# Float32 slots of 16 rows and row groups in both attentions of a two-layer adaLN kernel, and a last stage with eight buffers

## The chip, the cores and the metric

The kernel is one program on one core of a Trainium2 chip. The core has TensorE (PE, with its weight loads shown as PEld), VectorE (DVE), ScalarE (ACT), GpSimd (POOL) and SyncE (SP), which issues most of the DMAs. Each engine works through its own list in order, and semaphores alone tie the lists together. The metric is the device time of one execution in microseconds, the median of several.

## The reference

The input is `x` of 32 batches with 256 tokens of 128 channels in float32. Two layers follow each other. Each is

```python
mod = (silu(c) @ wmod).reshape(32, 6, 1, 128)     # sa, ca, ga, sb, cb, gb
h = layernorm(x) * (1 + ca) + sa
x = x + ga * attention(h)
h = layernorm(x) * (1 + cb) + sb
x = x + gb * experts(h)
```

Attention has 16 heads of 8 channels and a causal mask. In layer 0, q and k are divided by their root mean square and the scores go through `50*tanh(s/50)`. Layer 1 has neither, so its scores are large, and the softmax needs each row's maximum. The experts are eight, two of which are chosen for a token: in layer 0 with a capacity, one gelu and 512 hidden channels, in layer 1 with gates after the choice, a product of two projections, a second matmul with silu and biases throughout.

## The kernel before

The work runs in seven stages on one timeline: setup (constants, modulation vectors), first attention, routing, first experts, second attention, routing and experts again, and a last stage that adds the second experts' result to `x` and stores it. `x` stays in SBUF throughout.

**Attention** is a software pipeline over the 32 batches, written out by hand. In one step of the loop (`steps`, `step`) each engine calls its functions for several batches; `stage(n, work)` does `work` for the batch n ahead of the current b. So while b's scores are made, b+2's projections, b+1's queries and keys, b-1's output and b-2's second norm are under way. The order of the `stage` lines is the order on the engine.

PSUM has eight banks. Scores take banks 0 and 1 or 2 and 3 in turn, so a chunk is scored while the one before is read. Banks 4 and 5 serve the projections (`qkv_products`, L839), the transposed slots and, in layer 1, the maxima. Bank 6 takes the values (`values`, L930, L932), bank 7 the transposed output, the output projection and the router.

A chunk is 1024 columns of scores: kinds 0 and 1 are four heads with all 256 queries against the first 128 keys, kind 2 is eight heads with the second 128 queries against the second 128 keys. Six chunks (two halves of the heads) make a batch. ACT takes each through tanh and exp in layer 0 (L678, L680) and through exp alone in layer 1 (L682); POOL then sets the masked part to zero (L470).

**Precision by pieces.** The scores use 16-bit matmuls on all 128 rows. In layer 0, DVE writes q and k as a high and a low float16 part into slots of 32 columns a head (`front_slots`, L1225 to L1238), PE transposes these (L856) and DVE copies them (`front_copies`, L1268 and four 32-row copies, L1272) to places in `KT` that are zero elsewhere, so that four heads share 128 rows. In layer 1, `split` makes three bfloat16 pieces, ACT writes them twelve times a batch into slots of 64 columns (`fill_q`, `fill_k`, L640, L653), PE transposes queries and keys (L866) and DVE and ACT copy them (L1280, L1287, L667).

**The maxima** of layer 1 are scores with the queries as output rows (`max_scores`, L893), to which a matmul with a causal matrix adds -1e30 above the diagonal (L895). They come in twelve parts of one bank, in banks 4 and 5 in turn, and DVE reduces each (L1295, L1297). `fill_maxima` (L1305 to L1309) splits the negated maxima into three pieces and writes them into the query slots, PE transposes the slots again (`transposed_qm`) and ACT and DVE copy them (`copy_qm`, L660, L1316). With a slot of ones in the keys, the score matmul then subtracts the maximum by itself.

**The last stage** works in four buffers. For a batch, SP loads both chosen experts' rows (two DMAs) and the gate (a third), ACT scales four tiles (L795), DVE adds, multiplies by the gate and adds to `x` (L1535 to L1538), ACT issues the store (L800).

Of the kernel before, what the change touches and what calls it, by code (L numbers as in the profile page):

```python
# [15 lines left out]
P = 128  # L16
# [12 lines left out]
SLOT = (32, 64)  # L29
# [74 lines left out]
def adaln_kernel(nc, x, c_t, wmod, wqkv, wo, router, gate_b, exp0, exp1, out):  # L104
# [5 lines left out]
    with ExitStack() as ctx:  # L110
# [6 lines left out]
        def dram(name, shape, dt=f32):  # L117
# [18 lines left out]
        causal = sb("causal", [P, P], bf16)  # L136
        ps = ctx.enter_context(nc.psum_tensor("ps", [P, 8, 512], f32))
# [14 lines left out]
        pieces = sb("pieces", [P, 3, 512], bf16)  # L152
        ms = sb("ms", [P, 64])
        Qx = sb("Qx", [P, 2 * H * 64], bf16)
        Kx = sb("Kx", [P, 2 * H * 64], bf16)
        QT = [sb(f"QT{i}", [P, 8 * S], bf16) for i in range(2)]
        QTa = sb("QTa", [P, 8 * S], bf16)
        KT = [sb(f"KT{i}", [P, 2 * 8 * S], bf16) for i in range(2)]
# [13 lines left out]
        mxr = sb("mxr", [P, 3, 2 * H])  # L172


        iota_i = sb("iota_i", [P, 2 * NT + HI + NJ + 3 * E], i32)
# [19 lines left out]

        we = [probs_all[:, i * 1536:i * 1536 + max(W_E)] for i in range(4)]
# [3 lines left out]
              [KT[0][:, :].bitcast(f32)[:, i * 2 * D:(i + 1) * 2 * D].rearrange("p (s c) -> p s c", s=2) for i in range(8)]]  # L200
# [6 lines left out]
        yfin = [yin[0][:, :, :, :], yin[1][:, :, :, :]] + [QT[i][:, 0:8 * D].bitcast(f32).rearrange("p (k t c) -> p k t c", k=2, t=2)  # L207
                                                           for i in range(2)]
        gfin = [modG[0][:, :], modG[1][:, :], modF[0][:, 0:D], modF[1][:, 0:D]]
# [3 lines left out]

        final_dve = sem("final_dve")
        final_scaled = sem("final_scaled")
        final_used, final_in, stored = sem("final_used"), [sem(f"final_in{i}") for i in range(4)], sem("stored")
# [5 lines left out]
        for l in range(2):  # L222
            names = {}
            own = (("qk_psum", "tanh_done", "hidden_ready"),
                   ("pieces_dve", "slots_act", "tq_psum", "tk_psum", "qa_ready", "k_ready", "max_psum", "max_done", "m_ready",
                    "up_act", "z_ready", "mid_psum", "s_ready"))[l]
            for name in own + ("roots_dve", "front_dve", "front_pool", "xn_ready", "h_ready", "hT_psum", "hT_ready", "qkv_psum",
                               "qkv_ready", "slots_ready", "qk_ready", "v_ready", "score_psum", "exp_done", "masked",
# [14 lines left out]
        L[1]["combined"] = sem("combined")  # L243
        L[1]["y_in"] = [sem(f"y_in{i}") for i in range(2)]

        ROOTS = (22, 21)
        FRONT = (9, 7)
        PIECES = 4
        BACK = 2
        QK_STEPS = (5, 2)  # L250
        Q_SLOTS = ((0, 0, 3), (1, 3 * HD, 2), (2, 5 * HD, 1))
# [36 lines left out]
        def fours(eng, step):  # L288

            for p in range(4):  # L290
                step(Tile(0, p))
            with eng.Fori(1, NB // 4) as i:
                for p in range(4):
                    step(Tile(i, p))

# [8 lines left out]
        def heads(l):  # L304
            return P // SLOT[l]

        def chunk_blocks(c):

            half, kind = c // 3, c % 3
            if kind < 2:  # L310
                return [(i * S, S, half * 8 + kind * 4 + i, 0, 0) for i in range(4)]
            return [(i * P, P, half * 8 + i, 1, P) for i in range(8)]


        @block.sync
        def _(sp):
            sp.dma_start(wqkv_sb[:, :, :], wqkv.rearrange("l p n -> p l n")).then_inc(setup_dma, 16)
# [3 lines left out]
            sp.dma_start(probs[0][:, 0:1536].rearrange("p (l n) -> p l n", l=2),  # L321
                         wmod.rearrange("l p n -> p l n")).then_inc(setup_dma, 16)
            sp.dma_start(tanh[0][:, 0:2 * NB].rearrange("p (l n) -> p l n", l=2),
                         c_t.rearrange("l p n -> p l n")).then_inc(setup_dma, 16)

            sp.wait_ge(setup_dve, 12)
            for l in range(2):
                sp.dma_start(mod_dram[l * NB:(l + 1) * NB, :], probs[1][0:NB, l * 768:(l + 1) * 768]).then_inc(setup_dma, 16)
            sp.wait_ge(setup_dma, 128)
# [4 lines left out]
            for l in range(2):  # L334
# [52 lines left out]

                tiles(sp, NXG[l], w_first, w_step)
# [5 lines left out]
            def final_loads(b):  # L394
                wait(sp, final_used, b.index(1, -3))
                rows_ = y_dram[1].rearrange("(k n) c -> n k c", k=2)[ds(b.index(S), S), :, :]
                for t in range(2):
                    sp.dma_start(yfin[b.phase][:, :, t, :], rows_[t * P:(t + 1) * P, :, :]).then_inc(final_in[b.phase], 16)
                sp.dma_start(gfin[b.phase], mod_dram[ds(b.index(1, NB), 1), 5 * D:6 * D].to_broadcast([P, D])).then_inc(final_in[b.phase], 16)

            fours(sp, final_loads)
# [5 lines left out]
        def _(pool):  # L407
# [14 lines left out]
            for i in range(2):  # L422
                one(nc.gpsimd.memset(Vx[i][:, :, :, :], 0.0))
                one(nc.gpsimd.memset(KT[i][:, :].bitcast(f32), 0.0))
            one(nc.gpsimd.memset(Qx[:, :].bitcast(f32), 0.0))
            one(nc.gpsimd.memset(Kx[:, :].bitcast(f32), 0.0))
            pool.wait_ge(setup_pool, 14)
            for i in range(2):
                one(nc.gpsimd.memset(Vx[i][:, :, :, HD:HD + 1], 1.0))
# [383 lines left out]
        def _(pe):  # L813
# [7 lines left out]
            for l in range(2):  # L821
# [151 lines left out]
                def maxima(b, first, end):  # L973
                    for m in range(first, end):
                        max_scores(b, m)
# [607 lines left out]
```

## Time and profile before

| | |
|---|---|
| median of 3 runs | 2510.16 us (2509.14 to 2512.47) |
| the profiled execution | 2506.62 us |
| its span | 2504.9 us |
| granted TensorE clock, mean | 0.876 of 2.4 GHz |
| busy: PE, DVE, ACT, POOL | 1790.9, 1676.5, 1297.1, 1265.7 us |

The span is the time from the first to the last instruction; the execution lasts a little longer. Busy times are sums over stages with different limits: an engine with 67% of the span may be full in one stage and idle in the next. So the rows further down go by stretches of time.

### The profile page before, as it was taken

The numbers are of one execution on the slowest core, as the hardware profiler recorded it, in microseconds if no ns is written. First come the engines' busy times: TensorE is split into PE (matmuls) and PEld (weight loads), VectorE is DVE, ScalarE is ACT, GpSimd is POOL, SyncE is SP. The second block draws the span as 40 slices with busy tenths as digits, with TensorE's granted clock in tenths as the row PEclk, the third lists the DMA queues.
The fourth block names the chain that finished last, engine by engine and source line by source line (L and its number), as shares of the span: only waits on it lengthen the run. The fifth ranks groups of instructions, "written<-read, shape, count | busy, mean of one in ns | idle before, by whom it ended". The sixth has DMA issues, their size and how long they took to land.

```text
span 2504.9 us, 53313 instructions
## 1 busy us (share of the span) xinstructions
PE 1790.9 (71%) x15866; PEld 1357.3 (54%) x15868; DVE 1676.5 (67%) x4715; ACT 1297.1 (52%) x2219; POOL 1265.7 (51%) x1620
## 2 busy tenths in 40 slices
PE   3666676667447999847777877788777259999960
PEld 1444454445325888825555555555555138888750
DVE  6988888889792221137888888888888773333325
ACT  2877787778352222215656556565565153333325
POOL 3444444544305444355665665656653116777750
PEclk7888888888658999979999899998999659999985
DMA  1110111110004666620110110111100015665657
GB/s 49 32 29 28 34 32 28 28 32 23 15 0 142 185 188 186 175 55 23 34 32 25 34 29 26 33 29 30 31 20 17 10 58 172 189 199 190 190 139 205
DMA packets 139049, 186.38 MB, mean 74 GB/s; under 512 B 19387, under 2 KB 111807, under 8 KB 138960
## 3 DMA queue, kind: packets, MB, share of 16 engines
q1 hardware_dynamic: 112528, 145.66, 19.1%
q0 software_dynamic: 17728, 35.43, 6.2%
q10 hardware_dynamic: 8704, 4.20, 0.6%
q8 instruction: 45, 0.74, 0.1%
q14 instruction: 44, 0.36, 0.1%
HBM read 154.73 MB, written 31.39 MB: 74 GB/s over the span
## 4 chain that ended last, share of the span: by engine, by line
DVE 36%; PE 32%; issue 11%; DMA 10%; ACT 6%; POOL 3%; DVEq 1%; SPq 1%; ACTq 0%; POOLq 0%
DMA probs_all<-exp 7%; PE ps L1069 7%; PE ps L1093 5%; PE ps L893 3%; PE ps L1079 3%; DVE mxr L1295 3%; DVE KT L1272 3%; PE ps L866 3%; ACT KT L667 2%; PE ps L839 2%; DVE roots L1153 2%; ACT Kx L653 2%; PE ps L911 2%; PE ps L895 2%; DVE roots L1154 1%
## 5 line engine op out<-in xcount | busy, mean ns | idle before, releaser
L470 POOL TENSOR_SCALAR_AFFINE_SELECT probs_all<-probs_all 128x512 f32<-128x512 f32 (+1 forms) x384 | 309.3, 806 | 434.1 <-ACT probs_all L682 276.1
L1069 PE MATMUL ps<-xT,probs_all 128*128 128x256 f32 x1136 | 281.1, 391 | 42.8 <-DMA probs_all<-exp 24.0
L1491 DVE COPY xT<-ps 128x256 f32<-128x256 f32 x142 | 60.3, 425 | 306.7 <-PE ps L1057 306.7
L911 PE MATMUL ps<-QT,KT 128*128 128x256 f16 (+3 forms) x2048 | 259.4, 265 | 7.0 <-DVE KT L1272 2.9
L682 ACT ACTIVATE probs_all<-ps 128x1024 f32<-128x1024 f32 x192 | 192.7, 1021 | 124.4 <-PE ps L911 123.7
L1069 PEld LDWEIGHTS ps<-xT,probs_all 128*128 128x128 f32 x1136 | 206.6, 192 | 83.1 <-issue 37.7
L893 PE MATMUL ps<-KT,QTa 128*128 128x128 bf16 (+1 forms) x1024 | 184.3, 251 | 66.2 <-ACT KT L667 40.4
L1093 PE MATMUL ps<-probs_all,tanh 128*128 128x128 f32 x1704 | 213.8, 275 | 1.8 <-DVE yo L1507 1.2
L911 PEld LDWEIGHTS ps<-QT,KT 128*128 128x128 f16 (+1 forms) x2048 | 176.0, 106 | 66.3 <-issue 41.2
L1093 PEld LDWEIGHTS ps<-probs_all,tanh 128*128 128x128 f32 x1704 | 207.4, 192 | 6.1 <-issue 1.5
L678 ACT ACTIVATE tanh<-ps 128x1024 f32<-128x1024 f32 x192 | 195.3, 1017 | 27.1 <-PE ps L911 25.4
L680 ACT ACTIVATE probs_all<-tanh 128x1024 f32<-128x1024 f32 x192 | 203.0, 1057 | 6.0
L590 POOL DMA_INDIRECT KT<-h_dram,gat_i x142 | 138.3, 974 | 130.3 <-DVE gat_i L1484 87.4
L767 ACT ACTIVATE tanh<-ps 128x1024 f32<-128x1024 f32 x71 | 72.7, 1023 | 242.6 <-PE ps L1093 220.6
L1295 DVE TENSOR_REDUCE mxr<-ps 128x2 f32<-128x512 f32 x256 | 164.5, 684 | 26.7 <-PE ps L895 26.7
L571 POOL DMA_INDIRECT xg<-h_dram,idx x142 | 136.4, 961 | 81.2 <-POOL idx L567 56.6
L893 PEld LDWEIGHTS ps<-KT,QTa 128*128 128x128 bf16 x1024 | 97.0, 98 | 138.8 <-DVE mxr L1295 58.0
L930 PE MATMUL ps<-probs_all,Vx 128*32 128x256 f32 x2048 | 169.8, 405 | 1.8 <-POOL probs_all L470 1.7
L599 POOL DMA_INDIRECT y_dram<-yo,sca_i x142 | 143.3, 1009 | 54.2 <-issue 38.1
L895 PE MATMUL ps<-causal,identb 128*128 128x128 bf16 x1024 | 168.9, 220 | 0.0
L944 PE MATMUL ps<-identf,oT 128*128 128x128 f32 x512 | 87.7, 298 | 106.7 <-DVE LG L1347 97.8
L500 POOL DMA_INDIRECT yin<-y_dram,yidx x128 | 127.5, 996 | 57.4 <-issue 30.8
(226 smaller groups left out, 4234.6 us busy)
## 6 DMA issues: line engine op xcount, KB each, us to landing
probs_all<-exp SPq DMA_DIRECT2D x71, 707.0 KB
probs_all<-exp SPq DMA_DIRECT2D x71, 512.0 KB
modB<-mod_dram SPq DMA_DIRECT2D x64, 192.0 KB, 3.0
y_dram<-yo SPq DMA_DIRECT2D x71, 128.0 KB
modF<-mod_dram SPq DMA_DIRECT2D x64, 128.0 KB, 3.3
h_dram<-hB SPq DMA_DIRECT2D x64, 128.0 KB, 2.8
X<-x SPq DMA_DIRECT2D x32, 128.0 KB, 2.4
yin<-y_dram SPq DMA_DIRECT2D x32, 128.0 KB, 3.0
```

The lines of the kernel that those rows point to most:

```text
L470: nc.gpsimd.affine_select(out=v, in_=v, compare_op=ALU.is_ge, fill=0.0, base=0, pattern=[[0, v.shape[1]], [1, P]], channel_multiplier=-1). ...
L599: nc.gpsimd.indirect_dma_start(out=y_dram[1][:, :], out_offset=bass.IndirectOffsetOnAxis(sca_i[:, 2 * j + s_:2 * j + s_ + 1], 0), in_=yo[j ...
L678: nc.scalar.activation(tanh[c % 2][:, :], src, ACT.Tanh, scale=QK_SCALE / SOFTCAP).then_inc(q["tanh_done"], 1)
L680: nc.scalar.activation(dst, tanh[c % 2][:, :], ACT.Exp, scale=SOFTCAP).then_inc(q["exp_done"], 1)
L682: nc.scalar.activation(dst, src, ACT.Exp, scale=QK_SCALE).then_inc(q["exp_done"], 1)
L893: nc.tensor.matmul(ps[:, bank, col:col + n], QTa[:, g * S + qt * P:g * S + qt * P + P], kv[:, (i * ng + g) * S:(i * ng + g) * S + n], star ...
L895: last = nc.tensor.matmul(ps[:, bank, col + n - P:col + n], identb[:, :], causal[:, :], start=False, stop=True)
L911: last = nc.tensor.matmul(flat[:, col:col + n], kv[:, (i * ng + g) * S + kt * P:(i * ng + g) * S + kt * P + P], qv[:, g * S + q0:g * S + q ...
L930: nc.tensor.matmul(o, v, pr[:, g * 1024 + i * S:g * 1024 + (i + 1) * S], start=True, stop=False)
L1069: last = nc.tensor.matmul(o[:, f * ST:(f + 1) * ST], we[j.slot(4)][:, f * P:(f + 1) * P], xT[j.phase % 2][:, :], start=True, stop=True)
L1093: last = nc.tensor.matmul(ps[:, bank, s_ * P:(s_ + 1) * P], hid[j.phase % 2][:, h0 + f * ST + s_ * P:h0 + f * ST + (s_ + 1) * P], we[j.slo ...
L1295: ins = V.reduce_max(mxr[:, 0, H + 2 * m:H + 2 * m + 2], bank.rearrange("p (h n) -> p h n", h=2), AX.X)
```

## The change

Both attentions now compute their scores in float32, on groups of 32 rows.

- Slots are 16 columns a head (`SLOT = 16`). Sixteen heads are 256 columns, two transposes of 128 a token tile. In layer 0 only 8 of a head's rows exist: two sets of 64 rows for q and k, packed without slots in `qk2`. POOL reorders the columns of the projection weights in setup, so that heads come out in the order that the row groups need.
- The keys are no longer copied to separate places. One DVE product (L1245, L1252 of the new file) writes them two or four times, multiplied by `own_rows`, which is 1 in the rows of one head of a group and 0 in the others. A score matmul takes 32 rows, with one head's keys in them.
- In layer 0, `scores_by_rows` issues a chunk's matmuls in turn on two row groups, into two banks. Banks for scores still alternate.
- In layer 1, `four_groups` issues a score chunk of batch b on two row groups, into banks 0 and 1, and in turn with it one of six maximum chunks of batch b+1 on the other two, into banks 2 and 3. Each maximum chunk is 1024 columns and gets two causal matmuls. DVE reduces it in one instruction that negates and writes into the query slots. `split`, `fill_q`, `fill_k`, `fill_maxima` and the float16 steps of `front_slots` are gone; ACT copies the projections straight into slots (`copy_slots`).
- The last stage has eight buffers and one load a batch, since layer 1's scatter now puts a token's two rows next to each other. All gates are loaded at once, ahead of the second experts' weights. Its loops are unrolled.
- In setup the modulation inputs are loaded first.

The core of the diff (the reordering of weights, the address arithmetic of `values` and the last stage's DVE part are left out):

```diff
-SLOT = (32, 64)
+SLOT = 16
...
+                def scores_by_rows(b, c):
+                    wait(pe, q["tanh_done"], b.index(6, c - 1))
...
+                    for v in range(2 if kind < 2 else 4):
+                        for i in range(2):
+                            rows = slice(32 * (2 * half + i), 32 * (2 * half + i) + 32)
+                            if kind < 2:
+                                last = nc.tensor.matmul(ps[:, 2 * (c % 2) + i, v * S:(v + 1) * S], KTf[b.parity][rows, 2 * kind + v, 0:P],
+                                                        QTf[b.parity][rows, :], start=True, stop=True)
...
+                def four_groups(b, c, m):
+                    x = b.plus(1)
+                    scored, maximal = c is not None and b.exists(), m is not None and x.exists()
+                    if scored:
+                        wait(pe, q["exp_done"], b.index(6, c))
...
+                    if maximal:
...
+                        wait(pe, q["max_done"], x.index(6, m))
+                        half_x, kind_x = MAXIMA[m]
+                        n = 2 if kind_x < 2 else 4
+                    for v in range(4):
+                        for i in range(2):
+                            if scored and kind < 2 and v < 2:
+                                rows = slice(64 * half + 32 * i, 64 * half + 32 * i + 32)
+                                last = nc.tensor.matmul(ps[:, i, v * S:(v + 1) * S], KTf[b.parity][rows, 2 * kind + v, 0:P],
+                                                        QTm[b.parity][rows, kind * S:(kind + 1) * S], start=True, stop=True)
...
+                        for i in range(2):
+                            if maximal and kind_x < 2 and v < 2:
+                                rows = slice(64 * half_x + 32 * i, 64 * half_x + 32 * i + 32)
+                                nc.tensor.matmul(ps[:, 2 + i, v * S:(v + 1) * S], QTx[rows, kind_x * S + P:(kind_x + 1) * S],
+                                                 KTf[x.parity][rows, 2 * kind_x + v, :], start=v == 0, stop=False)
...
+                    if maximal:
+                        for i in range(2):
+                            diagonal = ps[:, 2 + i, :].rearrange("p (v n) -> p v n", v=n)
+                            last = nc.tensor.matmul(diagonal[:, :, diagonal.shape[2] - P:], identb[:, :],
+                                                    causal[:, :].unsqueeze(1).to_broadcast([P, n, P]), start=False, stop=True)
+                        last.then_inc(q["max_psum"], 1)
...
                 def copy_k(b):
-                    both = ps[:, 4:6, :].rearrange("p a b -> p (a b)").bitcast(i32)
+
                     dve.wait_ge(q["tk_psum"], b.index(1, 1))
                     wait(dve, q["score_psum"], b.index(6, -6))
-                    n = SLOT[1]
-                    V.tensor_copy(KT[b.parity][0:n, 0:ng * S].bitcast(i32), both[0:n, :]).then_inc(q["k_ready"], 1)
+                    V.tensor_tensor(KTf[b.parity].rearrange("p (g v) n -> p g v n", g=2),
+                                    ps[:, 5, :].rearrange("p (g n) -> p g n", g=2).unsqueeze(2).to_broadcast([P, 2, 2, S]),
+                                    own_rows[:, 4:6].unsqueeze(1).unsqueeze(3).to_broadcast([P, 2, 2, S]), ALU.mult).then_inc(q["k_ready"], 1)
...
+                if l == 1:
+                    sp.dma_start(gates, mod_dram[NB:2 * NB, 5 * D:6 * D].unsqueeze(0).to_broadcast([P, NB, D])).then_inc(gates_in, 16)
                 tiles(sp, NXG[l], w_first, w_step)
...
-            fours(sp, final_loads)
+            for b in range(NB):
+                if b >= NFIN:
+                    sp.wait_ge(final_used, b - NFIN + 1)
+                sp.dma_start(yfin[b % NFIN].rearrange("p t k c -> p t (k c)"),
+                             y_dram[1].rearrange("(n k) c -> n (k c)", k=2)[b * S:(b + 1) * S, :].rearrange("(t p) m -> p t m", p=P)
+                             ).then_inc(final_in[b % NFIN][0], 16)
```

What each engine now does in a step of layer 1 (in its written order) is moved throughout. PE before, in second attention, where the maxima begin (L866 are the transposed keys, L911 a score chunk, L893 and L895 a maximum and its causal part, which go on in this manner):

```order
L911 MATMUL ps<-QT,KT 128x128 x8
L866 MATMUL ps<-identb,Kx 128x128 x16
L911 MATMUL ps<-QT,KT 128x256 x4
L893 MATMUL ps<-KT,QTa 128x256
L895 MATMUL ps<-causal,identb 128x128
```

PE after the change, from the transposed output of b-1 (L961) to the projections of b+2 (L827); L902 and L906 are scores, L913 maxima, L922 their causal part, L817 the transposed h:

```order
L961 MATMUL ps<-identf,oT 128x128 x4
L902 MATMUL ps<-QT,KT_all 128x256 x2
L913 MATMUL ps<-KT_all,QTa 128x256 x2
L902 MATMUL ps<-QT,KT_all 128x256 x2
L913 MATMUL ps<-KT_all,QTa 128x256 x2
L922 MATMUL ps<-causal,identb 128x2x128 x2
L817 MATMUL ps<-identf,hF 128x128 x2
L961 MATMUL ps<-identf,oT 128x128 x4
L906 MATMUL ps<-QT,KT_all 128x128 x2
L913 MATMUL ps<-KT_all,QTa 128x256 x2
```

Scores and maxima stood in groups of their own before and alternate by pairs now, and a score chunk can no longer be issued before the maximum chunk that it is paired with. DVE before, in the second half of a step of second attention (L1295, L1297 reduce maxima, L1341 is the residual, L1305 to L1309 fill the slots, L1253 and L1254 are the pieces of b+2):

```order
L1295 TENSOR_REDUCE mxr<-ps 128x2 x4
L1341 TENSOR_TENSOR attn<-ps,modB 128x256
L1295 TENSOR_REDUCE mxr<-ps 128x2 x2
L1297 TENSOR_REDUCE mxr<-ps 128x4 x4
L1305 TENSOR_SCALAR mxr<-mxr 128x32
L1306 CAST Qx<-mxr 128x32
L1307 TENSOR_TENSOR mxr<-mxr,Qx 128x32
L1308 CAST Qx<-mxr 128x32
L1309 TENSOR_TENSOR Qx<-mxr,Qx 128x32
L1253 CAST pieces<-qkv 128x512
L1254 TENSOR_TENSOR qk<-qkv,pieces 128x512
```

DVE after the change, at the same place (L1262 and L1266 reduce maxima, L1291 is the residual, L1252 the product that writes the keys, the memset clears the maxima's column):

```order
L1262 TENSOR_REDUCE QKx<-ps 128x4
L1291 TENSOR_TENSOR attn<-ps,modB 128x256
L1262 TENSOR_REDUCE QKx<-ps 128x4
L1266 TENSOR_REDUCE QKx<-ps 128x2x2x2 x2
L1252 TENSOR_TENSOR KT_all<-ps,own_rows 128x1024
L1272 MEMSET QKx 128x2x16
```

Twelve reductions became six of twice the width, the residual still stands among them, and the five small steps and the pieces behind them are gone.

## Rows read from the trace of the kernel before

**Rows 1.** Stretches by stage: start and end, length, busy time, granted clock, DMA

```profile
47.00:665.00 618.00, 420.91 (x4398) 299.71 (x4396) 539.37 (x1459) 478.72 (x602) 295.33 (x375) 0.87 0.11 29
...
1077.00:1960.00 883.00, 663.92 (x7482) 468.24 (x7482) 714.93 (x1924) 496.44 (x864) 513.20 (x702) 0.92 0.11 29
...
2430.00:2505.00 75.00, 0.00 (x0) 0.00 (x0) 40.80 (x96) 40.88 (x128) 0.00 (x0) 0.50 0.71 196
```

**Rows 2.** Two inner stretches, all engines (PE, PEld, DVE, ACT, POOL); then tanh and exponentials alone

```profile
200.00:600.00 400.00, 273.36 (x2891) 194.92 (x2883) 356.90 (x964) 313.81 (x398) 197.56 (x252) 0.89 0.11 30
1250.00:1900.00 650.00, 513.06 (x5818) 362.98 (x5816) 545.98 (x1436) 385.72 (x674) 385.90 (x529) 0.93 0.11 29
...
200.00:600.00 400.00, 127.20 (x125) 0.89 0.11 30
...
1250.00:1900.00 650.00, 149.51 (x150) 0.93 0.11 29
```

**Rows 3.** Waits, first attention, 200 to 600: us in total, times, longest

```profile
PE ps L944 <- DVE LG L1347: 61.7, 21, 3.4
```

**Rows 4.** Timeline of PE in second attention: start, us, what, idle before and releaser

```profile
1625.72 1.07 PE L866 MATMUL ps<-identb,Qx 128*128 128x128 bf16 x16 [1.87 <-DVE Qx L1309]
```

**Rows 5.** Groups of DVE, first attention, 200 to 600: count, busy us, mean ns

```profile
L1272 DVE COPY KT<-ps 32x512 int32<-32x512 int32 x82 | 56.2, 685 | 2.5 <-PE ps L856 0.5
L1232 DVE CAST Kx<-qk 128x256 f16<-128x256 f32 x21 | 24.7, 1174 | 0.0
...
L1236 DVE TENSOR_TENSOR Kx<-qk,Kx 128x256 f16<-128x256 f32 x21 | 19.8, 943 | 0.0
L1236 DVE TENSOR_TENSOR Qx<-qk,Qx 128x256 f16<-128x256 f32 x21 | 17.4, 831 | 0.7
...
L1232 DVE CAST Qx<-qk 128x256 f16<-128x256 f32 x21 | 14.7, 702 | 0.7
```

**Rows 6.** Groups of DVE, second attention, 1250 to 1900

```profile
L1295 DVE TENSOR_REDUCE mxr<-ps 128x2 f32<-128x512 f32 x195 | 125.2, 684 | 18.5 <-PE ps L895 18.5
...
L1280 DVE COPY QTa<-ps 128x1024 int32<-128x1024 int32 x25 | 30.6, 1224 | 16.7 <-PE ps L866 16.4
L1333 DVE TENSOR_TENSOR y<-ps,rec 128x128 f32<-128x128 f32 x49 | 14.3, 292 | 1.7
...
L1341 DVE TENSOR_TENSOR attn<-ps,modB 128x256 f32<-128x256 f32 x24 | 10.1, 420 | 0.0
```

**Rows 7.** Timeline of ACT in first attention

```profile
483.11 1.01 ACT L678 ACTIVATE tanh<-ps 128x1024 f32<-128x1024 f32 x1
484.15 1.06 ACT L680 ACTIVATE probs_all<-tanh 128x1024 f32<-128x1024 f32 x1
485.11 0.37 ACT L692 ACTIVATE yT<-ps 128x256 f32<-128x256 f32 x1
```

**Rows 8.** Timeline of PE among the first experts, full clock

```profile
951.64 1.89 PE L1069 MATMUL ps<-xT,probs_all 128*128 128x256 f32 x8
953.37 0.38 PE L1057 MATMUL ps<-identf,xg 128*128 128x128 f32 x2
```

**Rows 9.** Timeline of PE in second attention, values and what follows

```profile
1607.14 0.61 PE L930 MATMUL ps<-probs_all,Vx 128*32 128x256 f32 x8
1607.57 0.39 PE L932 MATMUL ps<-probs_all,Vx 128*32 128x128 f32 x8
1607.89 1.07 PE L866 MATMUL ps<-identb,Qx 128*128 128x128 bf16 x16
```

**Rows 10.** Group of ACT, second attention, 1250 to 1900

```profile
L687 ACT ACTIVATE oT<-ps 128x512 f32<-128x512 f32 x50 | 29.8, 596 | 17.4 <-PE ps L932 17.4
```

**Rows 11.** Last stage: a group of the whole trace, then the timeline

```profile
L795 ACT ACTIVATE yin<-yin,G 128x128 f32<-128x128 f32 x64 | 20.4, 390 | 25.8 <-DMA modG<-mod_dram 25.0 <-issue 0.7
...
2435.34 1.28 ACT L795 ACTIVATE yin<-yin,G 128x128 f32<-128x128 f32 x4 [11.71 <-DMA modG<-mod_dram]
...
2438.15 0.45 ACTq L800 DMA_DIRECT2D out<-X  x1
```

**Rows 12.** Timeline of setup

```profile
9.39 0.26 ACT L615 ACTIVATE tanh<-tanh 128x64 f32<-128x64 f32 x1 [7.30 <-DMA tanh<-c_t]
```

**Rows 13.** Timeline of weight loads in second attention

```profile
1626.57 0.53 PEld L970 LDWEIGHTS ps<-router_sb,h2T 128*128 128x128 f32 x4
```

More of the change, by code:

```diff
@@ L838, in qkv_products @@
                     for t in range(2):
+                        if l == 0 and t == 1:
+                            wait(pe, q["qk_ready"], b.index(QK_STEPS[l], -QK_STEPS[l]))
+                        if l == 1 and t == 1:
+                            wait(pe, q["k_ready"], b.index(1, 0))
                         nc.tensor.matmul(ps[:, 4 + t, 0:3 * D], hT[:, t, :], wqkv_sb[:, l, :], start=True, stop=True).then_inc(q["qkv_psum"], 1)
@@ new lines, in transposed_qk @@
+                    last.then_inc(q["qk_psum"], 1)
+                def scores_by_rows(b, c):
+                    wait(pe, q["tanh_done"], b.index(6, c - 1))
+                    if c == 0:
+                        pe.wait_ge(q["qk_ready"], b.index(QK_STEPS[0], QK_STEPS[0]))
+                    half, kind = c // 3, c % 3
+                    for v in range(2 if kind < 2 else 4):
[4 more added lines that the diff above has]
+                                                        QTf[b.parity][rows, :], start=True, stop=True)
+                            else:
+                                last = nc.tensor.matmul(ps[:, 2 * (c % 2) + i, v * P:(v + 1) * P], KTf[b.parity][rows, v, P:S],
+                                                        QTf[b.parity][rows, P:S], start=True, stop=True)
+                    last.then_inc(q["score_psum"], 1)
@@ L867, in slots_transposed @@
+                def slots_transposed(b, k, bank, done):
+                    for g in range(2):
+                        for t in range(2):
+                            src = QKs[:, b.parity, t, k, g * 8:(g + 1) * 8, :].rearrange("p h n -> p (h n)")
+                            last = nc.tensor.transpose(ps[:, bank, g * S + t * P:g * S + (t + 1) * P], src, identf[:, :])
                     last.then_inc(done, 1)
                 def transposed_q(b):
-                    pe.wait_ge(q["slots_act"], b.index(12, 6))
@@ L898, in transposed_qm @@
[L898 to L914 removed]
+                    pe.wait_ge(q["qkv_ready"], b.index(2, 2))
@@ L928, in values @@
                                 v = Vx[b.parity][:, kt, h, :]
+                                first, second = head_at(half, g, i)
                                 if kt == 0:
-                                    nc.tensor.matmul(o, v, pr[:, g * 1024 + i * S:g * 1024 + (i + 1) * S], start=True, stop=False)
+                                    nc.tensor.matmul(o, v, pr[:, first:first + S], start=True, stop=False)
                                 else:
-                                    last = nc.tensor.matmul(o[:, P:S], v, pr[:, 2048 + (g * 4 + i) * P:2048 + (g * 4 + i + 1) * P],
-                                                            start=False, stop=True)
+                                    last = nc.tensor.matmul(o[:, P:S], v, pr[:, second:second + P], start=False, stop=True)
                     last.then_inc(q["pv_psum"], 1)
@@ L1231, in front_slots @@
-                    xs = [t_[:, 0:2 * H * SLOT[0]].bitcast(f16).rearrange("p (t h n) -> p t h n", t=2, h=H) for t_ in (Qx, Kx)]
-                    c.link(*[V.tensor_copy(xs[i][:, :, :, 0:HD], s[:, :, i]) for i in range(2)])
-                    low = (2 * HD, HD)
-                    high = (HD, 2 * HD)
-                    for i in range(2):
-                        V.tensor_tensor(xs[i][:, :, :, low[i]:low[i] + HD], s[:, :, i], xs[i][:, :, :, 0:HD], ALU.subtract).then_inc(q["front_dve"], 1)
```

473 lines of the change are left out of this document (192 added, 281 removed).

## The prediction

> **What bounds the kernel now.** I read the stretches by stage first, then the waits, then the timeline inside one step. The profiled execution took 2506.6 us (span 2504.9), 3.5 under the median of the runs (2510.2); the sum is made against 2506.6 and moved up by 3.5 at its end. The change reaches first attention (618 us), second attention (883 us) and the last stage (75 us) [rows 1]; routing and experts between them stay nearly as they are.
>
> A step of first attention: 125 tanh in 400 us are 20.8 steps of six, so 19.2 us a step; DVE is busy 356.9/20.8 = 17.1, ACT 15.1, PE 13.1, POOL 9.5 [rows 2]. DVE is the bound, and PE stands 61.7 us in 21 waits for DVE's logits copy, which sits behind the roots [rows 3].
>
> A step of second attention: 150 exponentials in 650 us are 25 steps, 26.0 us each; DVE 21.8, PE 20.5, POOL 15.4, ACT 15.4 [rows 2]. Nothing is full, so a ring of waits sets the step. PE stands 1.87 us in each until DVE has filled the maxima in [rows 4]. The granted clock is 0.93, so 14% of the time is at 1.2 GHz.
>
> **First attention, part by part.** DVE loses four 32-row key copies of 0.685 (2.74 us), two casts (1.17+0.70), two subtractions (0.94+0.83), a query copy of 512 columns (0.68, as the reduction of 512) and two small copies that I leave out: 7.1 us [rows 5, 6]. It gains a copy of 256 columns from PSUM, 0.42 as the product of that width, and one product of 1024 columns from PSUM. That shape is not in the trace. The 1024-column copy takes 1.22 [rows 6], and I take that; at worst twice, 2.4, at best 1.1. DVE comes to 17.1-7.1+1.6 = 11.6 us, which is under ACT, and ACT becomes the bound. A tanh and exp pair repeats after 2.0 us [rows 7]; six are 12.1, and the copies fill up to 15.1. I followed the step from the end of exponential 4: copy of y and pair 5 to 2.3; the first half's values keep PE until then, so chunk 0 of the next step is scored late and ACT stands 0.5; pairs 0 to 2 and copies to 10.6; the logits copy now comes at 8.7, so PE ends the projections at 10.2 and 10.8 and ACT has copied them at 11.6; 0.2 until chunk 3 is scored; two pairs to 15.9. PE scores in float32: a pass of 256 columns takes (953.37-951.64)/8 = 0.216 us on the full array [rows 8], a matmul is two passes, so four matmuls are 0.85 us on two row groups at once and 1.7 in turn. Either fits under a pair. For time at half clock and for waits that fall badly I add 0.6 (low end 0, high end 1.7): 16.5 us. Saved: 31 x (19.2-16.5) = **84 us**, between 50 and 105.
>
> **Second attention.** The ring loses the bfloat16 pieces, ACT's fills, DVE's five steps on the maxima and ACT's 64-row key copy. It gains this: banks 2 and 3 now hold maxima, one pair of banks is left for scores, and each of six maximum chunks is one DVE reduction of 1024 columns that PE waits for before it writes the next. 512 columns take 0.684, the 1024-column copy 1.22 [rows 6]; I take 1.22, bounds 1.1 and 1.37. A joint chunk is eight float32 matmuls on four row groups. No row group is in the trace, but four column groups are: eight passes of 256 columns in 1607.57-1607.14 = 0.43 us [rows 9], where the full array takes 8 x 0.216, weights included. If row groups do likewise a joint chunk takes 0.85; if not at all, 3.4. I take 0.85, by this nearest row. Changing the array's shape costs 0.10: eight passes of 128 columns, four at a time, are 0.22, and the full transposes behind them start after 0.32 [rows 9].
>
> The ring at full clock, in us from the copied queries of batch b. Chunk 0 alone 1.0; transposed next queries (they wait for DVE's cleared maxima) 1.7; values of b-1 3.1; ACT's copy 0.60 [rows 10] and four transposes 4.6. Chunk 1 with maximum 0: 0.95, mask products 0.32, end of the pipeline 0.2: 6.0; reduction 7.3; DVE's division, whose product is 0.29 [rows 6], 7.8; transposes 8.5. Chunk 2: scored at 9.6, exponential 10.6, copy of h 0.4, projections of b+2, six passes' worth or 1.3: 12.4. Chunk 3 13.9, reduction 15.2. Chunk 4 16.6; projection 0.65; DVE's residual 0.42, which stands ahead of maximum 3; reduction 18.9. Chunk 5 with mask products of 512 columns 20.7, reduction 21.9. Last maximum 23.7, reduction 25.0. Transposes 0.8, copy 0.60: 26.4. PE streams some 12.7 us of this ring. It now stands before every maximum, so I take 26% of the time at half clock for the 14% of now; with PE holding half of the ring that adds 1.8: 28.1. I take 28.0, 2.0 more than now: **+62 us** over 31 steps. Bounds 25.5 (-16) and 33.7 (+239, rival a). DVE falls to some 16 us a step and ACT to 11, and that buys nothing, since the ring goes through each in turn. POOL stays at 15.4; its masks are off the ring, as the second half's values stand a step later. The hidden cost would show there: a mask later than PE's values would hold PE's queue.
>
> Of row groups the Trainium skill, "TensorE: Matmul & The Clock Gate" (Part 3: Packing small matmuls), says that four of 512 columns ran 3.07 times as fast. By that a joint chunk would be 1.1 us and the ring some 1.5 longer. Column groups here reach four times; no run here shows row groups yet.
>
> **Last stage and setup.** A batch takes (2504.9-2435.3)/32 = 2.17 us. ACT holds 1.28 for the scalings and 0.45 for issuing the store, and it waits for gates that land last [rows 11]. With eight buffers and one load a batch these waits go and 1.73 is left: 32 x 0.44 = 14, less 3 since the queues already move 196 GB/s [rows 1]: -11 (0 to -16). All gates, 2 MB, go ahead of the first expert weights on SP's queue: 10.7 us at 196 GB/s, about half of it while PE waits for the first gathered rows anyway: +5 (0 to +11). In setup ACT waits 7.3 us for the conditioning load, sixth in its queue [rows 12]; as second it is 3 to 4 sooner, and four small DVE steps cost 1: -3. POOL's 17 weight copies lie beside the modulation chain.
>
> **Sum.** 2506.6-84+62-11+5-3 = 2475.6; as a median 2479, and I say 2478.
>
> **Rivals.** (a) Row groups share their weight loads, or pair up only by twos: 0.24. A float32 load of 128 columns repeats every 0.11 us: four in 0.53 with 0.2 for the last [rows 13]. Joint chunk 1 has 16 such loads, 1.7 us, chunk 5 has 32, 3.4; over the seven groups that is 7.7 us a step more, 31 x 7.7 = 239, time 2717. If groups overlap by twos only, it is 5 x 0.85 = 4.3 a step, 2611. This is the case on the slower side; it decides from a step 1.0 longer than mine, since the sum has 31 us in hand for 31 steps. For it: no row shows parallel loads of 128 columns. Against it: the loads of 32 columns keep up with four groups [rows 9]. The skill's same page (LDWEIGHTS) has a load's time go by its columns, not its rows; by that rule a load of 32 rows is as long as the full one, and loads in turn would cost what this rival says. (b) The clock falls further, 0.12: with half of the time at 1.2 GHz the ring is 30.5, time 2555. For it: eight stretches of 1 to 1.9 us in which PE stands. Against: PE streams as much a step as before. (c) The second attention's ring is shorter, as waits overlap better than my in-order reading and the clock holds, 0.14: 25.5 us a step, 2400. (d) First attention isn't shortened because PE's order, not DVE, is late there, 0.04: 19 us a step, 2555.
>
> **Chances and range.** My forecast holds 0.46, from 2435 to 2510. Within 0.2% (5 us) a difference cannot be told from none. Slower: (a) 0.24, (b) 0.10, (d) 0.03, the upper end of mine 0.01: 0.38; same 0.04; faster 0.58. The range goes from 2400 to 2615: it holds the milder form of (a) and leaves out its worse one and the far side of (c).
>
> **What would show it.** First attention: steps near 16.5 us, ACT over 90% busy, no wait of PE for the logits copy. Second: 0.85 to 1.1 us from a joint chunk's first matmul to its last score; at 1.7 and over rival (a) holds. Six reductions of 1.2 us a step, PE standing before each, step 28. A granted clock under 0.8 there would be (b). Last stage 1.8 us a batch. The forecast is wrong if the second attention's step is under 26 or over 30.

## The result: slower by 1.2%, and the profile after

The changed kernel takes 2542.8 us in the median of its runs, the kernel before 2511.3. The ratio is 1.0119, with a 95% interval from 1.007 to 1.0168. The forecast was 2478, faster: it was wrong in its sign. The first profiled execution (2582.1 us) was a disturbed one with a lower granted clock, so the rows below are of a second profile of the same kernel (run e5, 2545.9 us, span 2543.4), where nothing else is said.

The stretches by stage; columns as in [rows 1], and then two inner stretches as in [rows 2]:

```profile
38.00:581.00 543.00, 478.15 (x5040) 324.71 (x5038) 354.20 (x1192) 470.27 (x604) 289.53 (x377) 0.97 0.12 33
992.00:2035.00 1043.00, 711.26 (x7747) 464.43 (x7748) 524.93 (x1369) 327.55 (x482) 508.88 (x704) 0.87 0.09 25
2472.00:2543.00 71.00, 7.25 (x44) 6.25 (x42) 41.63 (x101) 43.03 (x134) 7.87 (x8) 0.58 0.61 180
200.00:500.00 300.00, 268.77 (x2850) 182.72 (x2851) 198.23 (x667) 265.42 (x343) 167.27 (x219) 0.98 0.12 35
1250.00:1900.00 650.00, 466.89 (x5290) 307.34 (x5290) 332.66 (x851) 222.45 (x328) 343.08 (x475) 0.91 0.10 26
```

In the fourth row ACT is busy 88% of first attention and PE 90%, DVE 66%. In the fifth nothing is full in second attention (PE 72%): DVE fell from 84% [rows 2] to 51%, and the step still grew. Laid against the trace of before, between the same events (first and last tanh, first and last exponential of second attention):

| stretch | before | after | difference | forecast |
|---|---|---|---|---|
| start to first tanh | 52.7 | 46.2 | -6.5 | -3 |
| first to last tanh | 597.5 | 518.6 | -78.9 | -84 |
| to the first exponential of second attention | 490.8 | 491.1 | +0.3 | 0 |
| first to last of these exponentials | 805.4 | 936.5 | +131.1 | +62 |
| from there to the end | 558.6 | 551.1 | -7.5 | -6 |

One row holds the whole miss: second attention cost 131 us where 62 were taken. Its step is 29.9 us in the mean of the 25 inner steps, which leave out the first three and the last three (26.2 before, 28.0 forecast).

What ends PE's waits for bank 7 in second attention, 1250 to 1900, from the list of waits (us in total, times, longest; 22 steps):

```profile
PE ps L961 <- DVE LG L1297: 35.1, 20, 2.6
PE ps L961 <- DVE y L1283: 34.6, 21, 1.7
```

L961 transposes the output of the values, L1297 is DVE's copy of the router's logits. In the forecast's ring the second wait is there, the first isn't. The trace of before had the same wait in the same stage, small (L944 and L1347 are these two instructions in the old file):

```profile
PE ps L944 <- DVE LG L1347: 11.3, 13, 1.5
```

The timeline of one step at nearly full clock (0.98) shows where it comes from now (start, us, engine, line; idle before and releaser in brackets):

```profile
1535.39 0.60 ACT L656 ACTIVATE QT<-ps 128x512 f32<-128x512 f32 x1 [1.44 <-PE ps L866]
1535.75 1.23 DVE L1252 TENSOR_TENSOR KT_all<-ps,own_rows 128x1024 f32<-128x1024 f32 x1 [1.25 <-PE ps L866]
1536.13 1.13 PE L902 MATMUL ps<-QT,KT_all 32*128 32x256 f32 x8
1537.30 0.47 DVE L1202 BATCH_NORM_STATS2 stB<-X 128x6 f32 x2
...
1539.36 0.60 ACT L676 ACTIVATE oT<-ps 128x512 f32<-128x512 f32 x1 [0.46 <-PE ps L950]
...
1541.35 0.17 DVE L1297 COPY LG<-ps 128x16 f32 x1
1541.67 0.63 PE L961 MATMUL ps<-identf,oT 128*128 128x128 f32 x4 [2.38 <-DVE LG L1297]
1542.23 0.48 PE L902 MATMUL ps<-QT,KT_all 32*128 32x256 f32 x2
1542.24 0.48 PE L913 MATMUL ps<-KT_all,QTa 32*128 32x256 f32 x2
...
1542.98 0.38 PE L902 MATMUL ps<-QT,KT_all 32*128 32x256 f32 x2
1542.99 0.38 PE L913 MATMUL ps<-KT_all,QTa 32*128 32x256 f32 x2
1543.31 0.39 PE L922 MATMUL ps<-causal,identb 128*128 128x256 bf16 x2
```

The queries are copied at 1535.99, and the values' own way is ready at 1539.96, 4.0 us later (3.7 in the forecast's ring). But DVE first writes the keys, then does statistics and roots, and only then copies the logits, at 1541.5. PE's transposes start 1.7 us late. The last rows settle another point: scores (L902) and maxima (L913) start 0.01 us apart on their row groups, and the joint chunk takes 1.1 us from its first matmul to the mask product (L922).

The second part of the miss is the clock. Three steps of the changed kernel and then two of before, each from one first exponential to the next; the second column is the step's length, the third from the end the granted clock. That is a mean over the levels 1.2 and 2.4 GHz: 0.76 says that 48% of the step was at 1.2.

```profile
1357.75:1385.27 27.52, 20.06 (x244) 13.46 (x244) 14.16 (x33) 10.23 (x15) 15.35 (x22) 0.96 0.10 24
1801.66:1834.02 32.36, 22.97 (x244) 15.04 (x243) 15.64 (x42) 10.13 (x16) 16.42 (x23) 0.84 0.11 27
1385.27:1420.13 34.86, 25.68 (x244) 16.37 (x243) 15.42 (x42) 10.13 (x15) 16.47 (x23) 0.76 0.09 26
```

```profile
1447.64:1473.37 25.73, 20.57 (x266) 14.66 (x264) 22.11 (x58) 15.47 (x29) 16.08 (x22) 1.00 0.11 31
1499.94:1526.76 26.82, 21.59 (x235) 14.98 (x234) 21.29 (x57) 15.58 (x28) 16.09 (x22) 0.88 0.12 29
```

A straight line through the 25 inner steps of this profile is 27.7 us and 0.40 more for each us at half clock (27.5 and 0.43 in the first profile); through those of before it is 25.5 and 0.20. The new ring feels the half clock twice as much. The line alone does not say which makes which, as a step with longer waits may also lose its clock; run e3 below changes the clock by itself.

### The profile page after: what moved, and what is told of

Same layout as the page of the kernel before. It is cut to its first block, busy times and chain, and to the rows that moved or that the text cites. A ratio compares the mean times of both kernels' runs of the same rounds, so it can differ in the third digit from the quotient of the medians.

```text
span 2579.3 us, 52410 instructions
## 1 busy us (share of the span) xinstructions
PE 1936.2 (75%) x16764; PEld 1401.4 (54%) x16764; DVE 1268.7 (49%) x3823; ACT 1117.3 (43%) x1835; POOL 1243.1 (48%) x1632
## 4 chain that ended last, share of the span: by engine, by line
PE 52%; DVE 17%; issue 12%; ACT 8%; DMA 6%; POOL 2%; ACTq 1%; DVEq 1%; SPq 0%; POOLq 0%
PE ps L1077 8%; PE ps L1101 6%; PE ps L902 5%; DMA probs_all<-exp 5%; ACT tanh L667 4%; PE ps L827 4%; PE ps L948 4%; PE ps L1087 3%; PE ps L854 3%; DVE QKx L1262 3%; PE ps L922 3%; PE ps L961 3%; PE ps L906 3%; PE ps L866 2%; PE ps L950 2%
## 5 line engine op out<-in xcount | busy, mean ns | idle before, releaser
L482 POOL TENSOR_SCALAR_AFFINE_SELECT probs_all<-probs_all 128x512 f32<-128x512 f32 (+1 forms) x384 | 303.6, 791 | 630.1 <-ACT probs_all L671 432.9
L1262 DVE TENSOR_REDUCE QKx<-ps 128x4 f32<-128x1024 f32 x128 | 156.6, 1223 | 219.0 <-PE ps L922 219.0
L902 PE MATMUL ps<-QT,KT_all 32*128 32x256 f32 x1024 | 172.1, 459 | 40.3 <-DVE QKx L1262 36.3
L595 POOL DMA_INDIRECT QKx<-h_dram,gat_i x142 | 138.3, 974 | 130.9 <-DVE gat_i L1434 88.0
L961 PE MATMUL ps<-identf,oT 128*128 128x128 f32 x512 | 91.4, 306 | 133.6 <-DVE LG L1297 53.1
L948 PE MATMUL ps<-probs_all,Vx 128*32 128x256 f32 x2048 | 187.4, 443 | 0.0
L913 PE MATMUL ps<-KT_all,QTa 32*128 32x256 f32 x1024 | 178.0, 473 | 10.9 <-DVE QKx L1262 8.9
L961 PEld LDWEIGHTS ps<-identf,oT 128*128 128x128 f32 x512 | 58.9, 151 | 168.4 <-issue 101.1
L1266 DVE TENSOR_REDUCE QKx<-ps 128x8 f32<-128x1024 f32 x64 | 78.4, 1226 | 145.4 <-PE ps L922 145.4
L854 PE MATMUL ps<-QT,KT_all 32*128 32x256 f32 x1024 | 148.3, 408 | 1.6 <-DVE KT_all L1245 1.6
```

The source lines that it names most:

```text
L482: nc.gpsimd.affine_select(out=v, in_=v, compare_op=ALU.is_ge, fill=0.0, base=0, pattern=[[0, v.shape[1]], [1, P]], channel_multiplier=-1). ...
L854: last = nc.tensor.matmul(ps[:, 2 * (c % 2) + i, v * S:(v + 1) * S], KTf[b.parity][rows, 2 * kind + v, 0:P], QTf[b.parity][rows, :], start ...
L902: last = nc.tensor.matmul(ps[:, i, v * S:(v + 1) * S], KTf[b.parity][rows, 2 * kind + v, 0:P], QTm[b.parity][rows, kind * S:(kind + 1) * S ...
L913: nc.tensor.matmul(ps[:, 2 + i, v * S:(v + 1) * S], QTx[rows, kind_x * S + P:(kind_x + 1) * S], KTf[x.parity][rows, 2 * kind_x + v, :], st ...
L948: nc.tensor.matmul(o, v, pr[:, first:first + S], start=True, stop=False)
L961: last = nc.tensor.transpose(ps[:, 7, g * P:(g + 1) * P], oT[b.parity][:, g * S + t * P:g * S + (t + 1) * P], identf[:, :])
```

## The experiments

**Is the rest of the sum right?** Run e4 keeps everything but second attention, which is taken from the kernel before (a part of the edit, against the changed kernel):

```
-    four_groups(b, 0, None)
-    stage(1, transposed_q)
+    stage(2, transposed_h)
+    stage(0, scores, 0)
...
-    stage(1, maxima, 3, 6)
...
+    stage(1, maxima, 6, 12)
+    stage(1, fill_maxima)
```

> First attention, setup and last stage of the changed kernel, second attention of the kernel before (64-element slots, bfloat16 pieces, all maxima in groups of their own). By the forecast's terms without second attention: 2511-84-11+5-3 = 2418; with the 75 us that the trace of after shows for first attention 2427. Theory that the missed step is second attention alone: 2410 to 2432. Rival, that part of the loss lies elsewhere (gates ahead of the experts' weights, the clock after first attention, POOL's setup copies): 2445 or more.

Measured: 2410.0 us, ratio 0.960 (0.9577 to 0.9623). The terms outside second attention hold together within 8 us of the 2418 that they give, so the miss is in second attention alone. This version also beats both kernels.

**The gates.**

```
-    if l == 1:
-        sp.dma_start(gates, mod_dram[NB:2 * NB, 5 * D:6 * D]...)
     tiles(sp, NXG[l], w_first, w_step)
+    if l == 1:
+        sp.dma_start(gates, mod_dram[NB:2 * NB, 5 * D:6 * D]...)
```

> The changed kernel with the one load of all gates behind the experts' weight loads of the second layer instead of ahead of the first. If the 2 MB ahead cost the 5 us that the forecast took (0 to 11): 2533 to 2543, and the stretch between the last exponential and the last stage is that much shorter. If the first gathered rows are later anyhow: no difference, 2540 to 2550; the last stage may start up to 10 us later, since the gates then land last.

Measured: 2538.1, ratio 1.0134 (1.0087 to 1.0182); the interval includes the changed kernel's own ratio. From the last exponential to the end it took 546.1 us, and 548 to 555 in the other profiles. That points the way of the term of 5 us, but neither number tells it from nothing.

**The logits.** Run e5 is the changed kernel once more; e1 moves one call on DVE:

```
+    stage(-3, back_logits)
     step_roots(b)
-    stage(-3, back_logits)
```

> The changed kernel once more, for a profile to set the others against. 2530 to 2555 us. Every theory says the same of the time. Fit of step against time at half clock: 27.5 us at full clock and 0.43 us more for each us at half clock, as in the first profile; mean step 29.3 to 29.9.

Measured for e5: 2547.4 us (1.016, 1.0119 to 1.0201), line 27.7 and 0.40, mean step 29.9.

> The changed kernel with DVE's copy of the router's logits moved ahead of the roots in second attention. Changed kernel: 2543 us; its step there about 29.5. Theory ring: in the timeline the first four value transposes (bank 7) wait for the logits copy, which ends a chain keys' product, statistics, roots of 5.7 us, where the values' own way ends at 4.0; so the move saves about 1.5 us in steps at full clock, less in the others: 25 to 40 us, time 2503 to 2518, waits of PE for the logits copy gone. Theory clock: the step is longer than forecast only because PE runs half of its work at 1.2 GHz; the wait hides behind slower values: time 2535 to 2545.

Measured for e1: 2510.8, ratio 1.0011 (0.9997 to 1.0024). One moved copy of 0.17 us takes away the whole loss. The windows of two steps of e1 show the ring bare:

```profile
1452.47:1478.86 26.39, 18.94 (x244) 12.86 (x244) 14.98 (x39) 10.12 (x15) 15.32 (x22) 1.00 0.10 26
1478.86:1509.17 30.31, 22.55 (x243) 14.93 (x242) 16.41 (x49) 10.12 (x15) 16.34 (x23) 0.87 0.10 30
```

At full clock the step is 26.39 us, and the forecast's hand ring said 26.4. In the changed kernel no inner step of either profile was under 27.5. PE's wait for the logits is gone from the list. The agreement is not luck in the sum, as the way through the step agrees too:

```profile
1450.48 0.60 ACT L656 ACTIVATE QT<-ps 128x512 f32<-128x512 f32 x1 [1.45 <-PE ps L866]
...
1457.19 1.23 DVE L1262 TENSOR_REDUCE QKx<-ps 128x4 f32<-128x1024 f32 x1 [0.90 <-PE ps L922]
...
1465.21 1.23 DVE L1262 TENSOR_REDUCE QKx<-ps 128x4 f32<-128x1024 f32 x1 [1.03 <-PE ps L922]
...
1468.79 1.22 DVE L1262 TENSOR_REDUCE QKx<-ps 128x4 f32<-128x1024 f32 x1
...
1474.87 1.23 DVE L1266 TENSOR_REDUCE QKx<-ps 128x8 f32<-128x1024 f32 x1 [1.84 <-PE ps L922]
```

Counted from the copied queries (1451.08), reductions 0, 2, 3 and 5 end after 7.3, 15.4, 18.9 and 25.0 us, and the forecast has 7.3, 15.2, 18.9 and 25.0. The second row of the windows shows what is left: 3.9 us more where 26% of the step is at 1.2 GHz.

**The keys.**

```
+    stage(2, transposed_k)
     stage(1, transposed_qm)
-    stage(2, transposed_k)
```

> The changed kernel with PE transposing the keys of b+2 ahead of the queries of b+1, while it would stand for the last maxima. Theory ring: DVE's product that writes the keys starts 1.3 us sooner, and roots and logits with it, so the first value transposes too: 20 to 40 us less than 2543, 2503 to 2523; the granted clock hardly moves. Theory clock: PE stands 0.6 us less before the lonely score chunk, so that chunk falls to half clock less often: some 10 us, 2530 to 2540.

Measured: 2525.7 (1.006, 1.0034 to 1.0086), between what the two theories said. Its shortest steps, at full clock, are 26.6. PE's waits for the logits in 1250 to 1900 fell from 35.1 us to 27.7, the longest from 2.6 to 1.8. The same wait is shortened from its other end, and not removed.

**The clock.** Run e3 has PE do idle work while it stands:

```
+    def filler(b):
+        for i in range(3):
+            nc.tensor.matmul(ps[:, 6, :], identb[:, :], causal..., start=True, stop=True)
...
+    stage(0, filler)   # ahead of transposed_o(-1, 1), qkv_products(2), and chunks 4 and 5
```

> The changed kernel with twelve more bfloat16 matmuls of 512 columns a step (four groups of three into the idle value bank, each ahead of a wait of PE, 0.64 us a group at full clock). Nothing of the result uses them. Theory clock: the granted clock in second attention rises from 0.84-0.90 to 0.95 or more, a step falls by 1 to 2 us: 2485 to 2515. Theory ring: the waits only fill, the clock rises little and the step stays or grows by some 0.3 us: 2540 to 2560.

Measured: 2504.0 (1.0004, 0.9978 to 1.003), 39 us under the changed kernel. The mean granted clock over second attention rose from 0.90 to 0.945, and the mean step fell from 29.9 to 29.0, though no useful work was taken away and the inner steps granted 0.96 or more now take 28.0 to 29.1. Two of its steps in a row:

```profile
1478.89:1508.02 29.13, 22.13 (x255) 14.15 (x254) 16.03 (x44) 10.13 (x15) 16.39 (x23) 0.98 0.10 28
1508.02:1537.92 29.90, 25.51 (x255) 15.85 (x255) 14.84 (x37) 10.23 (x15) 15.47 (x22) 0.84 0.10 26
```

So the clock is a cost beside the logits, not another name for it. The inner steps had 2.4 us less at half clock (3.3 for 5.6) and were 1.0 shorter, some 0.4 for each us, with the fillers' own time in it. The Trainium skill, "TensorE: Matmul & The Clock Gate" (Part 1: The HAM clock gate), has the chip set this clock by how busy PE has been of late; run e3 agrees, since only idle matmuls were added and the clock went up by 0.045.

**Does the ring pass through all six reductions?** Run e10 reduces only half of the keys in each; the other halves are left out of the maxima:

```
-    ps[:, 2:4, :].rearrange("p r (v n) -> p (r v) n", v=2)
+    ps[:, 2:4, :].rearrange("p r (v n) -> p (r v) n", v=2)[:, :, 0:P]
...
```

> The changed kernel with each of the six maximum reductions over only the first half of the keys (the other half of the maxima's columns is left out). A reduction falls from 1.23 to some 0.7 us. If the step is a ring through all six of them, as the forecast's working has it, a step is 6 x 0.54 = 3.2 us shorter at full clock, and shorter stands keep the clock: 2420 to 2450. If another engine or a wait beside them sets the step: over 2490.

Measured: 2464.0 us (0.982, 0.9791 to 0.9849). The groups of DVE in 1250 to 1900 (count, busy us, mean ns, idle before):

```profile
L1262 DVE TENSOR_REDUCE QKx<-ps 128x4 f32<-128x512 f32 x94 | 64.9, 690 | 136.5 <-PE ps L922 136.5
L1266 DVE TENSOR_REDUCE QKx<-ps 128x8 f32<-128x512 f32 x48 | 33.3, 693 | 100.6 <-PE ps L922 100.6
```

Each is 0.53 us shorter than the 1.22 of the changed kernel, yet the shortest inner step went from 27.5 only to 26.0, and the expectation missed by 14 us. The timeline of the changed kernel's first profile names those that are off the ring: reduction 1 ends at 1750.87 and chunk 3 starts at 1752.22, held by the projections; reduction 4 ends at 1761.55, as the values ahead of the last maximum do. Four of the six are on it, some 2.1 us, and the shortest steps show 1.5; where the rest goes is open. The expectation read the forecast's sum wrongly: it has five reductions, not six, since behind chunk 2 it goes on through the exponential and the projections. The fifth, reduction 4, costs nothing of its own.

**Do four row groups run at once?** Run e9 issues each joint chunk in two parts:

```
             if scored and i == 1 and v == (1 if kind < 2 else 3):
                 last.then_inc(q["score_psum"], 1)
+    for v in range(4):
         for i in range(2):
             if maximal and kind_x < 2 and v < 2:
```

> The changed kernel with each joint chunk issued in two parts: first all score matmuls (two row groups in turn), then all maximum matmuls (the two others). If the four row groups of the changed kernel do run at once, a joint chunk (five a step) takes about 1.7 to 1.9 us instead of 0.97 at full clock: 0.8 x 5 = 4 us a step on the ring, less what the scores' earlier end gives back, 30 steps: 2640 to 2680. If they share one path for weights (rival a of the prediction), the order makes no difference: 2535 to 2555.

Measured: 2602.2 (1.0371, 1.0344 to 1.0399), 55 us over run e5, 38 under the expected range and well above no difference. The timeline of PE, two chunks of different kinds (L914 is the maximum here, L923 the mask product):

```profile
1504.65 0.48 PE L902 MATMUL ps<-QT,KT_all 32*128 32x256 f32 x2
1504.67 0.48 PE L914 MATMUL ps<-KT_all,QTa 32*128 32x256 f32 x2
...
1505.74 0.39 PE L923 MATMUL ps<-causal,identb 128*128 128x256 bf16 x2
...
1508.59 0.82 PE L906 MATMUL ps<-QT,KT_all 32*128 32x128 f32 x10
1509.15 0.48 PE L914 MATMUL ps<-KT_all,QTa 32*128 32x256 f32 x2
...
1510.21 0.39 PE L923 MATMUL ps<-causal,identb 128*128 128x256 bf16 x2
```

In the first chunk the four score matmuls stand ahead in the program, and the first maximum still starts 0.02 us after the first score: PE took it out of turn, and the chunk lasts 1.1 us as in the changed kernel. In the second, with eight score matmuls ahead, the maximum comes 0.56 us late and the chunk takes 1.6. So the row groups do run at once. The order cost time in the chunk with eight score matmuls ahead, and none in the one with four.

**What the ring is worth.** Four versions that shorten it. Run e6 adds to e1 ACT's copy of h ahead of exponential 2:

```
     stage(0, softmax, 1)
+    stage(2, copy_h)
     stage(0, softmax, 2)
-    stage(2, copy_h)
```

> The changed kernel with two moves: logits ahead of the roots (alone 2511 us, step 26.4 at full clock), and ACT's copy of h ahead of exponential 2. Theory ring: copy of h is ready to go 3 us before exponential 2 ends and holds the projections and chunk 3 with it, so the full-clock step falls by another 1.2 to 25.2 us: 2470 to 2485. Theory that chunk 3 waits for maxima 1 as much as for the projections: full-clock step 26.0 to 26.4, time 2495 to 2511.

Measured: 2445.8 (0.9744, 0.9701 to 0.9788). The full-clock step is 25.2, as expected. The total is 24 us better than the range's lower end: the granted clock rose too, from 0.90 to 0.96, and the mean inner step fell from 28.4 to 26.1, twice what the full clock alone gives.

Run e7 adds the keys' order of e2 and moves the residual behind reduction 3:

```
-    stage(-1, back_residual)
-    stage(1, maxima, 3, 6)
+    stage(1, maxima, 3, 4)
+    stage(-1, back_residual)
+    stage(1, maxima, 4, 6)
```

> Four moves together: logits ahead of roots, copy of h ahead of exponential 2, residual of b-1 behind maxima 3 instead of ahead, keys of b+2 transposed ahead of the queries of b+1. Theory ring: 26.4-1.2-0.7-0.2 = 24.3 us at full clock; with the same share at half clock 26: 2420 to 2450. Theory clock: gains at full clock bring shorter busy stretches and more half clock, the mean step stays over 27: 2465 or more.

Measured: 2407.2 (0.9594, 0.9561 to 0.9627), 13 us under the expected range, full-clock step 24.5. Run e8 puts fillers of two matmuls into e7:

> The same four moves with eight idle bfloat16 matmuls of 512 columns a step (four groups of two, into the free value bank). Theory ring with clock: the fillers alone took the granted clock from 0.87 to 0.945 and the time down 39 us; here the waits are shorter, so part of them comes ahead of work: 0.3 to 0.8 us on the full-clock step, clock to 0.95, time 2405 to 2435. Theory that fillers only pay where the waits are long: 2440 to 2465, no better than without.

Measured: 2412.7 (0.9621, 0.9585 to 0.9657), no better than without, and the clock stays at 0.96. In e7 the fillers find neither the long waits nor the lost clock that they had in e3.

Run e11 takes e7 and lets DVE divide the first half of the values ahead of reduction 0:

```
+    stage(-1, back_values, 0)
     stage(1, maxima, 0, 1)
-    stage(-1, back_values, 0)
```

> The four moves of the fastest version so far (2407 us; step 24.5 at full clock), and DVE's division of the first value half ahead of maxima 0 instead of behind. In its timeline PE stands 1.7 us a step for that division, which sits behind the reduction of 1.23. Theory ring: PE has the second four transposes before maxima 0 end, chunk 2 then waits only for maxima 0: 1.1 us less a step, 23.4 at full clock: 2370 to 2385. Rival: the division now waits for transposes that come late, and delays maxima 0: 2400 to 2425.

Measured: 2375.6, ratio 0.947 (0.9454 to 0.9485), the fastest of all, 5.3% under the kernel before with all the parts of the change in it. One of its steps as a window:

```profile
1481.39:1504.72 23.33, 18.92 (x244) 12.83 (x244) 16.13 (x38) 10.23 (x16) 15.77 (x22) 1.00 0.12 34
```

And its timeline around reduction 0 in the next step (L1283 divides, L961 are the second four transposes):

```profile
1509.32 0.29 DVE L1283 TENSOR_TENSOR y<-ps,rec 128x128 f32<-128x128 f32 x1
1509.57 1.23 DVE L1262 TENSOR_REDUCE QKx<-ps 128x4 f32<-128x1024 f32 x1
1509.76 0.63 PE L961 MATMUL ps<-identf,oT 128*128 128x128 f32 x4
1510.85 0.38 PE L906 MATMUL ps<-QT,KT_all 32*128 32x128 f32 x2 [0.47 <-DVE QKx L1262]
```

The transposes run beside the reduction instead of behind it.

## Why the prediction was wrong, point by point

**First attention: right.** A step of 16.5 us was forecast, 16.5 measured; 78.9 us saved of 84. DVE's term was 11.6 a step, and is 198.23/18.2 = 10.9. PE no longer waits for the logits copy there, as forecast. "ACT over 90% busy" was a little high (88%). What the text did not name is PE, which is now at 90% there, as full as ACT.

**Setup and last stage: right within 4 us each.** Setup gave 6.5 for 3. The last stage goes at 1.7 us a batch, 1.8 forecast (scalings at 2488.40 to the end of the span, 55.0 us for 32). The gates' term of 5 is supported by e12, not shown.

**Second attention, first failed step: the logits.** "values of b-1 3.1; ACT's copy 0.60 [rows 10] and four transposes 4.6" follows ACT and PE and leaves out that bank 7 is shared: the transposes also wait for the logits copy. It stood in the profile of before for first attention, as 61.7 us [rows 3], and for second attention, as 11.3 us in 13 waits. The forecast read the first and put the second at nothing. The order of calls had it too: the keys' product now stands just ahead of statistics, roots and logits. Price: 27.6 (27.5 to 27.7 by the lines) instead of 26.4 in a step at full clock, 1.2 us. Run e1 gives 32 us for it, with what it changes in the clock.

**Second failed step: the price of the half clock.** "I take 26% of the time at half clock for the 14% of now; with PE holding half of the ring that adds 1.8." Worked out, 26% of 28 us are 7.3 us at half clock, half of them in PE, and half of those are lost: 1.8 us, or 0.25 for each us at half clock. The share was too high: the granted 0.91 of the inner stretch is 18%, over all steps 0.90 or 19%, 5.7 us of 29.9. The price was too low: at the measured 0.40 to 0.43 these cost 2.3 us. Why the price is so near to a half, no run separates. What remains is 26.4+1.2+2.3 = 29.9, the measured mean. The two errors are 1.2 and 0.5, and 26.4+1.8 is 28.2, where 28.0 was taken: together 1.9 a step, 59 us over 31. Less 6, since the step before was 26.2 and not 26.0, that is 53 of the 69 us missed. The other 16 lie in the first and last steps, which took 20.8 to 24.6 us before and 26.4 to 32.0 after. The forecast took all 31 steps as alike; what makes the outer ones so long is open.

**The rivals.** (a), shared weight loads, fell: a joint chunk takes 1.1 us, within the 0.85 to 1.1 that the forecast named as its sign. In turn the sixteen passes would be 16 x 0.216 = 3.5 us, so four groups are 3.2 times as fast here. The Trainium skill, "TensorE: Matmul & The Clock Gate" (Part 3: Packing small matmuls), has 3.07 times, or 1.13 us for this chunk; the trace agrees within 5%. The ring did not grow by the 1.5 us that the forecast drew from it: in e1 a joint chunk takes 1.5 us from its first matmul to its reduction, masks included, as the ring's 0.95+0.32+0.2 has it. The bound of 33.7 for (a) was worked out wrongly: 7.7 more than 28.0 is 35.7, which is what its 2717 stands for. (b), half of the time at 1.2 GHz, fell: the share was 19%, under the forecast's own 26%, and what was too small was its price. (c) fell: 29.9 for its 25.5. Steps of 25.2 to 25.7 at full clock came only with another order (e6). (d) fell. The slower side came by a mechanism that none of the rivals named.

**What the forecast said would prove it wrong.** "Under 26 or over 30": 29.9 is just inside, and still slower than before. The sum had 31 us in hand, one us a step, and two terms of the ring that were left out or too small took more than that.

## What to carry to other kernels

When a change empties the busiest engine, the step becomes a ring of waits, and every small instruction that shares a bank or a queue with it has a price: list all the waits of each instruction on the ring, also those for a tiny copy of another batch. A ring read at full clock needs the time at half clock added at a price read from the traces: here 0.4 us for each us, where 0.25 was taken. And before a change is given up, try the order of the small calls: here five of them were worth 167 us, from 1.2% slower to 5.3% faster.

## What the runs showed of the hardware

- PE starts matmuls of another row group ahead of earlier ones in the program (e9: a maximum 0.02 us after the first score, with three more scores in front of it). In the chunk with eight scores the first maximum came 0.56 us late.
- A reduction of 1024 float32 columns in PSUM takes 1.22 us, one of 512 takes 0.69, and whether it makes 4 or 8 maxima makes no difference.
- Idle matmuls of 512 bfloat16 columns raised the granted clock of a stretch from 0.90 to 0.945 and saved 39 us of 2543; in a version whose waits were shorter (e8) eight of them a step brought nothing.
